# Six local-attention layers: a second buffer for the shifted values, and a new order on all engines

### What does this kernel compute?

```python
def attn_layer(x, Wqkv, qs, ksc, Wo):
    q, k, v = jnp.split(x @ Wqkv, 3, -1)          # then split into heads
    q = l2norm(q) * qs
    k = l2norm(k) * ksc
    q = q * cos * scale + rotate_half(q) * sin * scale
    k = k * cos * inv + rotate_half(k) * sin * inv
    out = local_attention(q, k, v)                # own window and the one before
    return out.reshape(b, n, INNER) @ Wo
...
def ffn_layer(x, g, bln, W1, b1, W2, b2):
    xn = (x - mu) / jnp.sqrt(var + 1e-05) * g + bln
    a, gate = jnp.split(xn @ W1 + b1, 2, -1)
    return a * gelu(gate) @ W2 + b2
...
for i in range(6):
    x = attn_layer(shift_tokens(x), ...) + x
    x = ffn_layer(shift_tokens(x), ...) + x
```

### Which lines change?

`val` becomes two buffers, one for even and one for odd tiles, and each half of the values has one semaphore for each parity, so the transfers of tile m wait for the mixing of tile m-2. ACT's copy into `v_tok` also waits for the transfers of tile m-2. The orders of calls in the loops of TensorE, ACT, DVE and POOL are new; no call is added or dropped. DVE's loop is written one step further on (n+1 where n stood), so it starts at -3.

```diff
-        val = mem.sb("val", [P, TILES, PAIRS * DH])
+        val = mem.sb("val", [P, 2, TILES, PAIRS * DH])
...
-        values_by = lambda m: 5 * (m + 1) - 1
+        values_by = lambda m: 5 * (m // 2 + 1) - (m % 2 == 0)
...
-        first, last = -2, STEPS + 1
+        first, last = -3, STEPS + 1
...
-                if m >= 1:
-                    sp.wait_ge(mixed, 2 * m)
+                if m >= 2:
+                    sp.wait_ge(mixed, 2 * m - 2)
...
             for n in range(first, last):          # TensorE
                 score(n)
-                project_v(n, 1)
                 ffn_turn_back(n - 1)
-                project(n + 1, Q, 1)
+                project(n + 2, K, 0)
                 ffn_up(n - 1, ffn_gate, GATED, gates)
-                project(n + 2, K, 0)
+                project(n + 2, K, 1)
+                ffn_up(n - 1, ffn_x, 0, vals)
                 turn_probs(n, 0)
                 turn_probs(n, 1)
-                ffn_up(n - 1, ffn_x, 0, vals)
+                project(n + 2, Q, 0)
                 mix(n)
-                project(n + 2, K, 1)
+                project(n + 2, Q, 1)
                 turn_k(n + 1, 0)
                 turn_att(n, 0)
-                turn_k(n + 1, 1)
                 turn_att(n, 1)
+                project_v(n + 1, 0)
                 ffn_down(n - 1)
                 project_out(n)
+                turn_k(n + 1, 1)
                 turn_q(n + 1, 1)
-                project(n + 2, Q, 0)
+                ffn_turn(n)
                 turn_q(n + 1, 0)
-                ffn_turn(n)
-                project_v(n + 1, 0)
+                project_v(n + 1, 1)
...
                 eng.wait_ge(v_proj, 2 * m + h + 1)   # ACT, values_out
                 if m >= 1:
-                    eng.wait_ge(v_out[h], 16 * values_by(m - 1))
+                    eng.wait_ge(v_out[h][(m - 1) % 2], 16 * values_by(m - 1))
+                if m >= 2:
+                    eng.wait_ge(v_out[h][m % 2], 16 * values_by(m - 2))
...
             for n in range(first, last):          # ACT
-                attention_out(n - 1, 0)
-                attention_out(n - 1, 1)
-                keys_out(n, 0)
-                square(n + 1, K, 1)
-                keys_out(n, 1)
-                queries_out(n, 1)
-                queries_out(n, 0)
-                square(n + 1, Q, 0)
-                values_out(n, 0)
-                values_out(n, 1)
                 affine(n - 1)
                 exp(n, 0)
-                square(n + 1, Q, 1)
+                square(n + 2, K, 0)
                 exp(n, 1)
+                square(n + 2, K, 1)
                 probs_out(n, 0)
                 probs_out(n, 1)
                 gelu(n - 1)
-                square(n + 2, K, 0)
+                keys_out(n + 1, 0)
+                attention_out(n, 0)
+                attention_out(n, 1)
+                square(n + 2, Q, 0)
+                square(n + 2, Q, 1)
+                values_out(n + 1, 0)
+                keys_out(n + 1, 1)
+                queries_out(n + 1, 1)
+                queries_out(n + 1, 0)
+                values_out(n + 1, 1)
...
             for n in range(first, last):          # DVE
-                add_attention(n - 1)
-                norm_sums(n + 1, K)
-                ffn_statistics(n - 1)
-                weigh(n + 1, Q, 0)
-                ffn_normalise(n - 1)
-                softmax_shift(n, 0)
-                softmax_shift(n, 1)
-                weigh(n + 1, Q, 1)
-                sums(n)
-                norm_sums(n + 1, Q)
-                attention(n, 0, every)
-                attention(n, 1, lower)
-                attention(n, 1, upper)
                 gated_product(n - 1)
-                weigh(n + 2, K, 0)
+                norm_sums(n + 2, K)
+                weigh(n + 2, Q, 0)
                 add_ffn(n - 1)
-                weigh(n + 2, K, 1)
+                add_attention(n)
+                norm_sums(n + 2, Q)
+                ffn_statistics(n)
+                weigh(n + 2, Q, 1)
+                ffn_normalise(n)
+                softmax_shift(n + 1, 0)
+                softmax_shift(n + 1, 1)
+                weigh(n + 3, K, 0)
+                sums(n + 1)
+                weigh(n + 3, K, 1)
+                attention(n + 1, 0, every)
+                attention(n + 1, 1, lower)
+                attention(n + 1, 1, upper)
...
             for n in range(first, last):          # POOL
+                scale_to_one(n + 1, Q)
                 tables_ahead(n + 1)
-                rotate(n + 1, Q)
-                reciprocal_norms(n + 1, Q)
-                scale_to_one(n + 1, Q)
                 rotate(n + 2, K)
                 reciprocal_deviation(n)
                 reciprocal_norms(n + 2, K)
+                reciprocal_norms(n + 2, Q)
                 scale_to_one(n + 2, K)
+                rotate(n + 2, Q)
```

More of the change, by code:

```diff
@@ L1041, in layers @@
         exped = s("exped")
-        v_proj, v_taken, v_out = s("v_proj"), s("v_taken"), (s("v_out_even"), s("v_out_odd"))
+        v_proj, v_taken = s("v_proj"), s("v_taken")
+        v_out = [[s(f"v_out{h}_of_{p}_tiles") for p in ("even", "odd")] for h in range(2)]
         p_turned, p_out = s("p_turned"), s("p_out")
@@ L1082, in _ @@
                     if m >= 1:
-                        sp.dma_start(val[low:low + WIN, 0, :], v_tok[P - WIN:P, (m - 1) % 2, h, :]).then_inc(v_out[h], 16)
+                        sp.dma_start(val[low:low + WIN, m % 2, 0, :], v_tok[P - WIN:P, (m - 1) % 2, h, :]).then_inc(v_out[h][m % 2], 16)
                     sp.wait_ge(v_taken, 2 * m + h + 1)
-                    sp.dma_start(val[low + WIN:low + 64, 0, :], source[0:WIN, :]).then_inc(v_out[h], 16)
+                    sp.dma_start(val[low + WIN:low + 64, m % 2, 0, :], source[0:WIN, :]).then_inc(v_out[h][m % 2], 16)
                     for g in range(1, TILES):
-                        sp.dma_start(val[low:low + 64, g, :], source[WIN * (g - 1):WIN * (g + 1), :]).then_inc(v_out[h], 16)
+                        sp.dma_start(val[low:low + 64, m % 2, g, :], source[WIN * (g - 1):WIN * (g + 1), :]).then_inc(v_out[h][m % 2], 16)
                 l = (m - 1) // TILES + 1
@@ L1186, in mix @@
                 pe.wait_ge(p_out, 2 * m + 2)
-                pe.wait_ge(v_out[0], 16 * values_by(m))
+                pe.wait_ge(v_out[0][m % 2], 16 * values_by(m))
                 pe.matmul(ring[2][:, 0:1], shared.identb[:], mask8[:, 0, 0:1], start=True, stop=True, skip_group_check=True)
-                pe.wait_ge(v_out[1], 16 * values_by(m))
+                pe.wait_ge(v_out[1][m % 2], 16 * values_by(m))
                 for q in range(PAIRS):
@@ L1195, in mix @@
                                            tokens(pT, h)[:, q, WIN * g:WIN * g + WIN],
-                                           tokens(val, h)[:, g, q * DH:q * DH + DH],
+                                           tokens(val, h)[:, m % 2, g, q * DH:q * DH + DH],
                                            start=True, stop=True, skip_group_check=True)
@@ L1541, in _ @@
             for h in range(2):
-                dve.memset(val[64 * h:64 * h + WIN, 0, :], 0.0).then_inc(pads_done, 1)
+                dve.memset(val[64 * h:64 * h + WIN, 0, 0, :], 0.0).then_inc(pads_done, 1)
             dve.memset(kT[:, :, 0:LEAD], 0.0).then_inc(kT_clear, 1)
```

### Where does the old version spend its time?

How to read it: one execution, slowest core, us unless ns; L and a number is a source line. 1 busy time by engine, 2 the same in 40 slices (tenths; PEclk the granted TensorE clock), 3 DMA queues, 4 the chain that set the end, 5 groups by cost and what they waited for, 6 DMA issues and landing times.

```text
span 793.6 us, 22018 instructions; the slowest of 8 cores (776.8 to 793.6 us)
## 1 busy us (share of the span) xinstructions
PE 652.8 (82%) x8880; PEld 411.2 (52%) x8880; DVE 565.7 (71%) x1240; ACT 410.5 (52%) x864; POOL 413.0 (52%) x317
## 2 busy tenths in 40 slices
PE   2743868999999665998888999799889889899885
PEld 1411323555565322666666666566666656666564
DVE  5799532365655555778886898789788888788863
ACT  2422632245435223456664675566566656566664
POOL 1143000000000079777986897688787887787740
PEclk9975885599988967999998999999999999999997
DMA  8800000000000011222234221422152125122220
GB/s 272 273 0 0 1 3 0 1 1 1 1 1 0 25 50 47 55 54 55 58 77 147 65 66 48 169 62 55 51 191 57 50 58 189 43 65 65 53 73 17
DMA packets 24581, 49.64 MB, mean 63 GB/s; under 512 B 4832, under 2 KB 8928, under 8 KB 23584
## 3 DMA queue, kind: packets, MB, share of 16 engines
q1 hardware_dynamic: 23520, 47.18, 20.1%
q10 hardware_dynamic: 960, 1.06, 0.5%
HBM read 22.92 MB, written 0.26 MB: 29 GB/s over the span
## 4 chain that ended last, share of the span: by engine, by line
PE 31%; SPq 12%; DMA 9%; issue 6%; ACT 3%; POOL 2%; DVE 2%; POOLq 0%; ACTq 0%; DVEq 0%
DMA lay_val<-lay_v_tok 9%; SPq L1088 8%; PE lay_qk L1118 6%; PE lay_ring L1123 6%; PE lay_ring L1219 5%; PE lay_ring L1194 5%; SPq L1086 3%; PE lay_ring L1206 3%; PE lay_ffn_x L1256 2%; PE lay_ring L1151 2%; ACT lay_v_tok L1325 2%; SPq L1084 1%; PE lay_ring L1167 1%; ACT lay_sq L1296 1%; POOL lay_rn L1590 1%
## 5 line engine op out<-in xcount | busy, mean ns | idle before, releaser
L1599 POOL TENSOR_TENSOR lay_qka<-lay_qkc,lay_qks 128x512 f32<-128x512 f32 x96 | 119.9, 1270 | 66.9 <-DVE lay_qks L1431 66.6
L1590 POOL TENSOR_TENSOR lay_rn<-lay_n2c,all_minus_half 128x16 f32<-128x16 f32 x48 | 139.5, 2906 | 3.8 <-DVE lay_n2c L1418 3.3
L1118 PE MATMUL lay_qk<-all_w_qkv,all_x 128*128 128x512 f32 x192 | 111.2, 667 | 2.7 <-DVE lay_qks L1431 1.5
L1610 POOL TENSOR_TENSOR lay_qkr<-lay_qka,lay_rn 128x512 f32<-128x512 f32 x96 | 98.6, 1048 | 3.8
L1431 DVE TENSOR_TENSOR lay_qkc<-lay_qk,lay_cos 128x512 f32<-128x512 f32 x96 | 66.1, 688 | 29.9 <-ACT lay_sq L1296 25.8
L115 POOL TENSOR_TENSOR lay_ln_rstd<-lay_ln_vareps,all_minus_half 128x4 f32<-128x4 f32 x1 | 1.0, 1007 | 158.1 <-DVE lay_ln_vareps L109 158.1
L1123 PEld LDWEIGHTS lay_ring<-all_ident,lay_qkr 128*128 128x128 f32 x384 | 45.5, 147 | 53.4 <-issue 42.0
L1123 PE MATMUL lay_ring<-all_ident,lay_qkr 128*128 128x128 f32 x384 | 61.2, 284 | 12.0 <-POOL lay_qkr L1610 9.9
L1194 PE MATMUL lay_ring<-lay_val,lay_pT 64*32 64x64 f32 x3072 | 38.0, 239 | 34.2 <-DMA lay_val<-lay_v_tok 34.2
L1431 DVE TENSOR_TENSOR lay_qks<-lay_qk,lay_sin 128x512 f32<-128x512 f32 x96 | 65.2, 679 | 0.0
L1331 ACT ACT_TABLE_LOAD x48 | 61.6, 1283 | 0.9
(11 more groups left out here) (211 smaller groups left out, 1388.0 us busy)
## 6 DMA issues: line engine op xcount, KB each, us to landing
lay_val<-lay_v_tok SPq DMA_DIRECT2D x144, 128.0 KB, 2.5
all_w_qkv<-w_qkv SPq DMA_DIRECT2D x6, 1536.0 KB, 8.3
lay_val<-lay_v_tok SPq DMA_DIRECT2D x94, 64.0 KB, 2.1
all_w_o<-w_o SPq DMA_DIRECT2D x6, 512.0 KB, 9.1
all_w_heads<-w_heads SPq DMA_DIRECT2D x1, 2048.0 KB, 12.4
all_w<-w SPq DMA_DIRECT2D x6, 341.0 KB, 7.9
all_w<-w SPq DMA_DIRECT2D x6, 192.0 KB, 9.4
rwkv_w_kvr<-w_kvr SPq DMA_DIRECT2D x1, 768.0 KB, 11.0
```

The source lines that it names most:

```text
L1118: pe.matmul(qk_ps[j][:], x0[:, at:at + P], w_qkv[:, l % 2, c0:c0 + BANK], start=True, stop=True).then_inc(proj[w], 1)
L1590: pool.tensor_tensor(rn[:, w, :], n2c[:, w, :], shared.minus_half[:, 0:HEADS], ALU.pow).then_inc(rnorm[w], 1)
L1599: pool.tensor_tensor(half(qka[:, w, :], j), half(qkc[:, w, :], j), half(qks[:, w, :], j), ALU.add).then_inc(rotated[w], 1)
L1610: pool.tensor_tensor(heads(qkr[:, w, :])[:, :, j * HALF:(j + 1) * HALF], cut(qka[:, w, :], j), rn[:, w, :].unsqueeze(2).to_broadcast([P, H ...
```

### What were the times without the change?

| what | value |
|---|---|
| time, median of 3 runs | 800.66 us (799.96 to 804.49) |
| the profiled execution | 795.39 us, its span 793.6 us |
| cores of the profiled execution | 776.8 to 793.6 us, granted clock 0.902 to 0.928 |
| TensorE busy | 652.8 us, 82% |
| DVE, POOL, ACT busy | 565.7, 413.0, 410.5 us |
| chain that ended last | PE 31%, SPq 12%, DMA 9%, issue 6% |
| landing of a 128 KB and of a 64 KB issue into `val` (median) | 2.5 and 2.1 us |

### What was expected?

TensorE was taken to bound the layers, working 17.35 of 19.04 us a step. From 800.7 us, the 34.2 us wait for the values was removed and 6 us added back: about 773 us, range 757 to 792.

### Faster or slower?

The edit saved 5.0% of the run time.

| | before | after |
|---|---|---|
| time, median | 800.95 us (799.96 to 804.49) | 762.43 us (758.55 to 764.18) |
| span of the eight cores | 776.8 to 793.6 us | 744.7 to 760.1 us |
| layers: first projection to first mixing, median of 8 cores | 35.0 us | 29.9 us |
| layers: first to last mixing (23 steps), median of 8 cores | 453.2 us, 19.70 a step | 427.8 us, 18.60 a step |
| TensorE's wait for the values, median of 8 cores | 30.2 us | 0.0 us |

The kernel is faster: the ratio is 0.9497, with a 95% interval of 0.9423 to 0.9571; one more run of after, not in the table, took 755.85 us.

The account below looks back on a forecast made before the run.

Parts of the forecast that it names:

- The wait for the values goes: TensorE, before the mixing: most of its 34.2 us wait over 24 tiles for shifted copies of the values disappears.
- the second half of the values is projected behind the scores: TensorE's order: this late projection was named as the visible cause of the values wait, 1.4 us a tile.
- a net return of 6 us: TensorE, layers: new waits behind ACT's work, less the old order's small waits that fall out, add 6 us.
- the step time: Layers, one mixing to the next: about 18.7 us a step, still above TensorE's 17.35 us floor.
- The copy of the turned keys behind ACT's gelu: ACT's 3.8 us block of table loads and gelu delays this copy; TensorE's first value projection waits 0.5 us a tile.
- wait of 0.3 us a tile for the last queries: TensorE, before the next scores: it waits 0.3 us for the last copy of queries.
- POOL's ring closing late: POOL's reciprocal deviation precedes two reciprocal norms, DVE's softmax follows; about 1 us more a tile, 825 us; slower given 0.07.

### Why the prediction came out as it did

The forecast was 773 us in a range of 757 to 792, from 800.7; the kernel took 762.43 us. The time fell into the range and the main wait went, but the cause given for that wait was only a part of it, the sum of what comes back was wrong, and one stage was left out.

*The wait for the values goes: held.* The prediction took TensorE's wait of 34.2 us for the transfers of the values (the slowest core; 30.2 us as the median of eight) as what the change removes. After, it is 0.0 us. The main cause of the measured gain is this: both halves of the values are projected and copied earlier, the first a good 4 us before the second, so that their transfers are issued in time. Moving only those two projections and one copy in the old order, with one buffer, took the stretch from the first of the 24 mixings to the last from 453.2 to 430.9 us, where the whole change reaches 427.8, and the time from 794.91 to 773.41 us. Undoing only that in the new order put 16.1 us back in this stretch. The two parts of the change overlap: the rest of the order without the places of the values still leaves the stretch 9.3 us shorter than before.

*Its cause, "the second half of the values is projected behind the scores": this step failed.* With only that half moved ahead of the scores, 18.7 of the 30.2 us of waiting stayed, and TensorE's idle time did not fall at all. What held the mixing up is the chain of issues: SyncE issues the ten transfers of a tile one after another, 0.58 us each in the median, one ahead and the other nine from the copy of the first half on. It stood in the trace of before (core 3; start, duration; the last row but one reads nothing of this tile's second half):

```profile
600.95 0.54 SPq L1084 DMA_DIRECT2D lay_val<-lay_v_tok  x1
...
609.85 0.53 SPq L1086 DMA_DIRECT2D lay_val<-lay_v_tok  x1
...
610.42 2.42 SPq L1088 DMA_DIRECT2D lay_val<-lay_v_tok  x3
...
612.88 0.58 SPq L1084 DMA_DIRECT2D lay_val<-lay_v_tok  x1
...
613.51 0.57 SPq L1086 DMA_DIRECT2D lay_val<-lay_v_tok  x1
```

Three more follow until 616.20, and hardly a gap lies between the nine. Counted from the end of the first half's copy, the last issue ended 6.3 us later before, and 6.5 us later when the second half was copied 2.1 us sooner: its data lay ready and waited for the queue. The first half alone would not have been enough either. The second half's copy ended at 612.66 and its last four issues took 2.69 us, so by these rows the last could have ended at about 615.4, only 0.8 us earlier; that is an estimate, and no run moved the first half alone. The move that counted was of both halves. The Trainium skill, "DMA: Bandwidth & Descriptors", section "Issuing engines are not separate DMA queues", says that starting transfers from several engines saves only the sequencer's time to start them, "which is usually small relative to the DMA itself". For one transfer the trace agrees: an issue is about a quarter of the 2.1 to 2.5 us from its start to the landing. For the chain it does not: nine in a row took 6.35 us in this step. Whether two engines that share the issues would shorten the chain was not tried.

*The second buffer.* The prediction gave it no term, and that held: alone it left the stretch at 453.7 us and the wait at 32.6 us, and the new order without it took 426.3 us. Of a tile's ten transfers the mixing of the tile before held only the first: in the step above that mixing ended at 600.89 us and the first transfer left at 600.95, 8.9 us before the copy that the other nine waited for. The Trainium skill, "Trainium Kernel Development and Optimization", section "Best Practices", advises "Double-buffer for performance: Overlap DMA with compute"; in this kernel the transfers overlapped already, and the second buffer is not worth a measurable time.

*What comes back, "a net return of 6 us": this step failed, and it was luck that the step time came out near.* The prediction took the 34.2 us away, added 6, and left the time in which TensorE works as it was. From first to last mixing TensorE's idle time fell from 51.1 to 33.4 us (medians of eight cores). So of some 30 us of waiting only about 18 were saved, and some 12 us came back as other waits, twice the 6. The copy of the turned keys behind ACT's gelu costs TensorE 4.2 us in 17 waits (the slowest core), where 12 us (0.5 us a tile) were estimated, and no wait of 0.3 us a tile for the last queries shows. On core 7, what grew in that stretch was the wait for DVE's sum of attention and input (from 1.2 to 5.2 us), for the turned keys (3.8), for the normalised rows (3.1), and time without an instruction to run (from 7.6 to 12.1).

What hid this is TensorE's busy time, which the prediction held fixed: it fell from 402.1 to 393.9 us. About 2 us of it is that four products of the projections lie outside the stretch in the new order. A part goes with the clock. Before, the granted clock stood at half (1.2 GHz) for 20.5 us of the stretch (median of eight cores), in 42 spells on the eight cores together; 34 of them began within 1.5 us of the end of a wait for the values. On core 7, from 601.3 to 604.0 us, TensorE worked 1.30 of 2.70 us at full clock, in the wait for the values; from 604.5 to 607.9 the clock was 0.50, and the mixing took 2.05 us, where it takes 1.48 in its neighbour. With the new order and one buffer, where that wait is 0.3 us, the half clock comes to 8.6 us. No run takes the busy time apart further. A step came to 18.60 us, where about 18.7 was forecast.

The rest of the order moves the waits more than it shortens them in the steady steps. On core 7, with the values early and the old order otherwise, TensorE waits 18.7 us for the probabilities and 7.1 for the normalised rows; after the whole change it is 6.0 and 5.0 us, other waits have taken their place, and the stretch went only from 425.8 to 423.7 us.

*The missing term: the start of the layers.* The sum held only steady steps. From the first projection to the first mixing the kernel before takes 35.0 us, after 29.9 us, and every kernel with the old order 34.9 us or more, all as medians of eight cores. Before, TensorE waits 7.07 us there for POOL's scaled queries (upper row, core 4); after, 1.51 us (lower row, core 4). By the two timelines, TensorE gets the scaled queries 22.7 us after the first projection before and 20.7 us after, as POOL's table product (1.40 us) and the queries' reciprocal norms (2.90 us) no longer stand between the scaled keys and them. From there to the first mixing it takes 12.5 and 9.2 us, as projections that followed the wait before are done ahead of it:

```profile
297.38 1.11 PE L1123 MATMUL lay_ring<-all_ident,lay_qkr 128*128 128x128 f32 x4 [7.07 <-POOL lay_qkr L1610]
```

```profile
291.86 1.09 PE L1124 MATMUL lay_ring<-all_ident,lay_qkr 128*128 128x128 f32 x8 [1.51 <-POOL lay_qkr L1613]
```

These 5.1 us are about half of the 10.6 us by which the forecast was too slow. That reading is of one core of each kernel, and no run took this stage's causes apart. That it belongs to the rest of the order is shown: with the value places alone moved the stage stayed at 34.9 us, with them alone undone it was 31.5 us, and with one buffer 30.0 us. The other half is not assigned. The cores of the profile before reach the layers anywhere from 267.9 to 284.0 us, and the metric is the slowest core. The kernel before also took 787.5 to 798.3 us when it was measured again beside the experiments, not 800: a part of the 38.5 us between the two times may lie in its first runs, and the stages account for about 31 (25.5 in the steady stretch, 5.1 ahead of it, 0.8 behind it).

*The strongest way to the other side, POOL's ring closing late, 825 us: did not happen.* POOL waits for DVE ahead of the reciprocal deviation, 80.9 us over 24 tiles, so it is there in time, and TensorE waits only 3.2 us in 9 places for the normalised rows (the slowest core).

### What carries over to other kernels?

Where an engine waits for a transfer, look at how long the queue was busy issuing ahead of it: many small transfers behind one another make a chain, and here both its head and the data of its tail had to come earlier. To see whether a second buffer can help, look at what the transfers themselves waited for: here nine of ten waited for the copy of new data, not for the release of the old buffer. When a wait goes, look at the engine's idle time and not at that row alone: with both halves early and the square behind, the wait was gone and the idle time was still 51.1 us. Count the start of a pipelined loop apart from its steady steps, since a new order changes both.

### What did the runs show of the hardware?

One issue on SyncE's queue took 0.58 us in the median and 1.1 us or more in one of twenty, and the next began about 0.04 us after it had ended where its data were ready (before, eight cores); landing took 2.1 to 2.5 us in the median, before and after.

The wait for the values went together with a lower clock: of 42 spells of half clock before, 34 began within 1.5 us of the end of such a wait, and with the wait gone the half clock went from 20.5 to 8.6 us a core (new order, one buffer).

TensorE sometimes has nothing to run in the middle of a run of 128 small products, without any engine to wait for:

```profile
568.32 1.28 PE L1168 MATMUL lay_ring<-lay_kT,lay_qT 64*32 64x64 f32 x105
...
570.94 0.42 PE L1168 MATMUL lay_ring<-lay_kT,lay_qT 64*32 64x64 f32 x23 [1.34 <-issue]
```

Over the layers such waits come to 12.9 us after and 9.9 us before, as medians of eight cores. They fall within some of the 24 steps: the step with this one took 19.41 us, its neighbour without one 17.54 us. The DMA records of the traces point at the loading of instructions, of which the page has one row (queue, transfers, MB, share):

```profile
q8 instruction: 70, 1.15, 0.6%
```

From first to last mixing, all 96 such waits of before and 92 of the 93 of after (eight cores together) ended 1.1 to 1.7 us after one of this queue's 16 KB transfers had ended. Each core has 62 such transfers in that stretch, so most of them bring no wait. No run changed this, so the cause is read and not tested.

A neighbouring engine's small order can eat a gain: one copy that ACT made before a square and not after it left DVE idle for 30.8 us in place of 9.0 (core 6, 320 to 755 us), and lengthened the steady stretch by 10.4 us (441.3 against 430.9 us).
